# Query weights folded in another order, and queries ahead of the turn of the maxima

### What is the reference?

```python
# 4 batches of 256 rows, width 256; 16 heads, K=128, D_C=64, D_CQ=192, R=64
h = layernorm(x)
q_hk  = (h @ Wq.T).reshape(b, s, H, K)
q_big = einsum('bshk,hkq->bshq', q_hk, w_kc_q)
q_r   = einsum('bshq,hqr->bhsr', q_big, W_qr)
k_r   = einsum('bld,hdr->bhlr', kv_rope, W_kr)
attn  = softmax(einsum('bhsr,bhlr->bhsl', q_r, k_r))
ctx_c = einsum('bhsl,bld->bhsd', attn, kv_rope)
out   = einsum('bhsd,hkd->bshk', ctx_c, w_kc_kv).reshape(b, s, H*K) @ Wo.T
x = x + tanh(g_xattn) * out
x = x + tanh(g_ffn) * (layernorm(x) @ (weight * scale[:, None]).T + bias)
```

### What does the change do?

The product of a pair was (Wq' G) Wkr, with G = w_kc_q W_qr; it is now Wq' (G Wkr). The first product gives G turned, so that its halves lie on different partitions; the second multiplies it with the key weights; the third multiplies the query weights with that. The copy between the second and third product has 128 columns instead of 256. Loads of `wq` and `wkr` change places. From step 2 on, the queries are issued ahead of the turn of the maxima instead of behind it, and one stretch of filling matmuls (`lulls`) is 2 instead of 8 long.

```diff
@@ -252,9 +252,9 @@
             load(f1w[:], w_f1[0], f1w_in)
             load(x_sb[:, 0:2, :], x[:, 0:2, :], x_in[0])
             load(ident_sb[:], identity, ident_in)
+            load(wkr[:], w_kr[0], wkr_in)
+            load(kvp[:, 0:KV_1], kv_tables[:, 0:KV_1], kvp_in[0])
             load(wq[:], w_q[0], wq_in)
-            load(kvp[:, 0:KV_1], kv_tables[:, 0:KV_1], kvp_in[0])
-            load(wkr[:], w_kr[0], wkr_in)
             load(x_sb[:, 2:4, :], x[:, 2:4, :], x_in[1])
             load(kvp[:, KV_1:], kv_tables[:, KV_1:], kvp_in[1])
             load(x_sb[:, 4:, :], x[:, 4:, :], x_in[2])
...
@@ -280,14 +280,14 @@
 
 
             reload(f1w[:], w_f1[1], f1_done, 1, f1w_in)
-            reload(wq[:], w_q[1], f2_done, 1, wq_in)
-            reload(wkr[:], w_kr[1], f3_done, 1, wkr_in)
+            reload(wkr[:], w_kr[1], f2_done, 1, wkr_in)
+            reload(wq[:], w_q[1], f3_done, 1, wq_in)
             load(gate[:], gates.partition_broadcast(P), gate_in)
             copy_queries(0, 0)
             reload(f1w[:], w_f1[2], f1_done, 2, f1w_in)
             put_maxima(0, 0)
             copy_queries(0, 1)
-            reload(wq[:], w_q[2], f2_done, 2, wq_in)
+            reload(wkr[:], w_kr[2], f2_done, 2, wkr_in)
             copy_queries(0, 2)
 
             def step(p):
...
@@ -298,7 +298,7 @@
                     if is_at_most(p, NP - 2) or b + 3 < B:
                         copy_queries(p + (b + 3) // B, (b + 3) % B)
                     if b == 0 and is_at_most(p, NP - 3):
-                        reload(wkr[:], w_kr[p + 2], f3_done, p + 2, wkr_in)
+                        reload(wq[:], w_q[p + 2], f3_done, p + 2, wq_in)
                     if b == 0 and p >= 1:
                         reload(wo[:], w_o[p], nf_done, p, wo_in)
                     if p == 0 and b == 1:
...
@@ -309,7 +309,7 @@
                     if b == 1 and is_at_most(p, NP - 4):
                         reload(f1w[:], w_f1[p + 3], f1_done, p + 3, f1w_in)
                     if b == 2 and is_at_most(p, NP - 4):
-                        reload(wq[:], w_q[p + 3], f2_done, p + 3, wq_in)
+                        reload(wkr[:], w_kr[p + 3], f2_done, p + 3, wkr_in)
 
             for p in range(NP):
                 step(p)
...
@@ -410,9 +410,9 @@
                 wait(act, f1_done, p + 1)
                 nc.scalar.activation(g_sb[:], ps_w(p, 1)[:, 0:P], ACT.Copy).then_inc(g_set, 1)
 
-            def fold_mt(p):
+            def fold_gk(p):
                 wait(act, f2_done, p + 1)
-                nc.scalar.activation(mt_sb[:], ps_w(p, 2)[:, 0:DM], ACT.Copy).then_inc(mtsb_set, 1)
+                nc.scalar.activation(gk_sb[:], ps_w(p, 2)[:, 0:P], ACT.Copy).then_inc(gk_set, 1)
 
             def fold_m(p):
                 wait(act, f3_done, p + 1)
...
@@ -800,25 +800,25 @@
                 wait(pe, f1w_in, 16 * (p + 1))
                 kcq = f1w[:, 0:2 * 2 * K].rearrange("q (c h k) -> q c h k", c=2, h=2)
                 wqr = f1w[:, 2 * 2 * K:].rearrange("q (c h r) -> q c h r", c=2, h=2)
-                for h in range(2):
-                    for c in range(2):
-                        ins = mm(ps_w(p, 1)[:, R * h:R * h + R], kcq[:, c, h, :], wqr[:, c, h, :], c == 0, c == 1)
+                for c in range(2):
+                    for h in range(2):
+                        ins = mm(ps_w(p, 1)[R * h:R * h + R, 0:K], wqr[:, c, h, :], kcq[:, c, h, :], c == 0, c == 1)
                 ins.then_inc(f1_done, 1)
 
             def fold_2(p):
 
                 wait(pe, g_set, p + 1)
+                wait(pe, wkr_in, 16 * (p + 1))
+                mm(ps_w(p, 2)[:, 0:P], g_sb[:], wkr[:], True, True).then_inc(f2_done, 1)
+
+            def fold_3(p):
+
+                wait(pe, gk_set, p + 1)
                 wait(pe, wq_in, 16 * (p + 1))
-                for h in range(2):
-                    ins = mm(ps_w(p, 2)[R * h:R * h + R, 0:DM], g_sb[:, R * h:R * h + R], wq[:, h, :], True, True)
-                ins.then_inc(f2_done, 1)
-
-            def fold_3(p):
-
-                wait(pe, mtsb_set, p + 1)
-                wait(pe, wkr_in, 16 * (p + 1))
                 for c in range(IC):
-                    ins = mm(ps_w(p, 3)[:, P * c:P * c + P], mt_sb[:, P * c:P * c + P], wkr[:], True, True)
+                    for h in range(2):
+                        ins = mm(ps_w(p, 3)[:, P * c + DC * h:P * c + DC * h + DC], wq[:, h, P * c:P * c + P],
+                                 gk_sb[:, DC * h:DC * h + DC], True, True)
                 ins.then_inc(f3_done, 1)
 
             def fold_n(p):
...
@@ -1008,9 +1008,12 @@
                     p2, b2 = p + (b + 2) // B, (b + 2) % B
                     opening = is_opening(p, b)
                     g = 4 * p + b
+                    if g >= 2 and (is_at_most(p, NP - 2) or b + 3 < B):
+                        wait(pe, qlo_set, g + 3)
+                        queries(p + (b + 3) // B, (b + 3) % B)
                     if p == 0 and b in (1, 2):
                         pe.wait_ge(max_set, 2 * b + 3)
-                        lulls(4 * b, ps_s[:, 1, :])
+                        lulls((0, 4, 2)[b], ps_s[:, 1, :])
                     if looks_1:
                         turn_maxima(p1, b1)
                     if opening:
...
@@ -1020,9 +1023,9 @@
                         keys(3)
                     if p == 0 and b == 1:
                         scores_t(0, 1)
-                    if not opening and (is_at_most(p, NP - 2) or b + 3 < B):
+                    if g == 1:
                         wait(pe, qlo_set, g + 3)
-                        queries(p + (b + 3) // B, (b + 3) % B)
+                        queries(1, 0)
                     if looks_2 and not opening:
                         scores(p2, b2, 1)
                     if p == NP - 1 and b == B - 1:
```

More of the change, by code:

```diff
@@ L105, in flamingo_kernel @@
         g_sb = sb("g_sb", [P, P])
-        mt_sb = sb("mt_sb", [P, DM])
+        gk_sb = sb("gk_sb", [P, P])
         m_hi = sb("m_hi", [P, 2, IC, P], F32R)
@@ L196, in flamingo_kernel @@
             "ctt_done", "o_done", "xt2_done", "ffn_done"))
-        xthi_set, khi_set, g_set, mtsb_set, mhi_set, nhi_set = (sem(n) for n in (
-            "xthi_set", "khi_set", "g_set", "mtsb_set", "mhi_set", "nhi_set"))
+        xthi_set, khi_set, g_set, gk_set, mhi_set, nhi_set = (sem(n) for n in (
+            "xthi_set", "khi_set", "g_set", "gk_set", "mhi_set", "nhi_set"))
         qhi_set, phi_set, mxt_set = (sem(n) for n in ("qhi_set", "phi_set", "mxt_set"))
@@ L474, in exps @@
                     if is_at_most(p, NP - 3):
-                        fold_mt(p + 2)
+                        fold_gk(p + 2)
                     elif p == NP - 1:
@@ L496, in _ @@
             fold_g(0)
-            fold_mt(0)
+            fold_gk(0)
             turned_high(0)
@@ L505, in _ @@
             normalise(2)
-            fold_mt(1)
+            fold_gk(1)
             queries_high(0, 1)
@@ L869, in folded @@
                 if 1 <= b and 0 <= p <= NP - 3:
-                    wait(pe, (None, g_set, mtsb_set, mlo_set)[b], p + 3)
+                    wait(pe, (None, g_set, gk_set, mlo_set)[b], p + 3)
             def scores_t(p, b):
```

### Where does the old version spend its time?

One profiled execution on the slowest core, in us unless ns is written; L12 is line 12 of the kernel. 1 busy time (PEld: TensorE's weight loads), 2 busy tenths in 40 slices (PEclk: granted clock), 3 DMA queues, 4 the chain that ended last, 5 costly groups with the idle time before them and its releaser, 6 DMA issues.

```text
span 179.9 us, 4756 instructions
## 1 busy us (share of the span) xinstructions
PE 171.8 (95%) x1808; PEld 150.2 (83%) x1808; DVE 135.5 (75%) x313; ACT 124.3 (69%) x240; POOL 88.5 (49%) x70
## 2 busy tenths in 40 slices
PE   7989999999999999999999999988999999999992
PEld 5776778889889898898988988868768999999992
DVE  3699976887788778788788778877864587777863
ACT  3476798888888887888878888888797533333310
POOL 0387239745665486644665456655486421111220
PEclk9999999999999999999999999999999999999999
DMA  6963425428415434351632511321300000010003
GB/s 175 285 166 85 106 57 169 108 61 243 131 34 145 109 79 118 99 118 43 171 98 47 134 30 30 107 58 34 98 9 0 0 4 29 29 33 29 5 0 117
DMA packets 10278, 15.25 MB, mean 85 GB/s; under 512 B 1552, under 2 KB 5136, under 8 KB 10256
## 3 DMA queue, kind: packets, MB, share of 16 engines
q1 hardware_dynamic: 10256, 14.95, 30.8%
HBM read 9.63 MB, written 1.05 MB: 59 GB/s over the span
## 4 chain that ended last, share of the span: by engine, by line
PE 67%; DVE 22%; ACT 4%; DMA 3%; issue 2%; SPq 1%; DVEq 0%
PE ps_t L795 21%; PE ps_a L795 19%; PE ps_c L795 14%; DVE mx L637 9%; PE ps_s L795 7%; DVE q_hl L630 6%; PE ps_s L891 3%; DMA x_sb<-x_rows_dram 3%; PE ps_t L917 1%; SPq L250 1%; PE ps_s L917 1%; DVE stats L596 1%; ACT p_f L466 1%; DVE xt_lo L575 1%; PE ps_t L1074 1%
## 5 line engine op out<-in xcount | busy, mean ns | idle before, releaser
L387 POOL TENSOR_TENSOR p_lo<-p_f,p_hi 128x1024 f16<-128x1024 f32 x32 | 68.5, 2143 | 49.5 <-ACT p_hi L483 49.5
L637 DVE TENSOR_REDUCE mx<-ps_s 128x2 f32<-128x512 f32 x64 | 44.0, 690 | 15.6 <-PE ps_s L795 14.7
L466 ACT ACTIVATE p_f<-ps_t 128x1024 f32<-128x1024 f32 x32 | 32.8, 1024 | 11.2 <-PE ps_t L795 11.2
L483 ACT ACTIVATE p_hi<-ps_t 128x1024 f16<-128x1024 f32 x32 | 32.7, 1023 | 0.0
L430 ACT ACTIVATE q_hl<-ps_a 64x256 fp32r<-64x256 f32 x64 | 24.3, 379 | 7.5 <-PE ps_a L795 7.1
L795 PEld LDWEIGHTS ps_c<-v_hi,p_hi 128*128 128x128 f16 x256 | 23.7, 98 | 6.3 <-issue 3.7
L630 DVE TENSOR_TENSOR q_hl<-ps_a,q_hl 64x256 fp32r<-64x256 f32 x64 | 27.1, 423 | 1.7 <-ACT q_hl L430 0.4
L795 PE MATMUL ps_c<-v_hi,p_hi 128*128 128x65 f16 x256 | 26.9, 196 | 0.2 <-DVE cx L647 0.2
L795 PE MATMUL ps_c<-v_lo,p_hi 128*128 128x64 f16 x256 | 26.7, 193 | 0.0
L795 PE MATMUL ps_c<-v_hi,p_lo 128*128 128x65 f16 x256 | 26.7, 193 | 0.0
L795 PE MATMUL ps_t<-q_hl,k_hi 128*128 128x512 f32 x64 | 25.6, 400 | 0.0
(11 more groups left out here) (139 smaller groups left out, 377.6 us busy)
## 6 DMA issues: line engine op xcount, KB each, us to landing
q_hm<-q_hl SPq DMA_DIRECT2D x32, 128.0 KB, 2.3
wo<-w_o_dram SPq DMA_DIRECT2D x8, 320.0 KB, 2.9
f1w<-w_f_dram SPq DMA_DIRECT2D x8, 288.0 KB, 3.0
wq<-w_q_dram SPq DMA_DIRECT2D x8, 256.0 KB, 3.0
out_dram<-y SPq DMA_DIRECT2D x8, 128.0 KB, 1.7
x_sb<-x_rows_dram SPq DMA_DIRECT2D x2, 256.0 KB, 4.0
wkr<-w_kr_dram SPq DMA_DIRECT2D x8, 64.0 KB, 2.1
x_sb<-x_rows_dram SPq DMA_DIRECT2D x1, 512.0 KB, 6.4
```

What stands on the lines that cost most here:

```text
L387: nc.gpsimd.tensor_tensor(p_lo[:, b].rearrange("p j h s -> p (j h s)"), p_f32[:, b % 2, :], p_hi[:, b].rearrange("p j h s -> p (j h s)"), ...
L466: nc.scalar.activation(p_f32[:, b % 2, :], scores_t, ACT.Exp)
L483: nc.scalar.activation(p_hi[:, b].rearrange("p j h s -> p (j h s)"), scores_t, ACT.Exp).then_inc(phi_set, 1)
L637: nc.vector.tensor_reduce(mx[:, b, 2 * h:2 * h + 2], ps_s[:, h, :].rearrange("p (c l) -> p c l", c=SC), AX_X, ALU.max).then_inc(max_set, 1)
```

### How fast was the old version?

| what | value |
|---|---|
| time, median of 3 | 182.2 us (182.02 to 182.21) |
| profiled execution | 181.73 us, span 179.9 us |
| PE (TensorE matmuls) | 171.8 us, 95% of the span |
| DVE (VectorE) | 135.5 us, 75% |
| ACT (ScalarE) | 124.3 us, 69% |
| POOL (GpSimd) | 88.5 us, 49% |
| chain that ended last | PE 67%, DVE 22%, ACT 4%, DMA 3% |

### What did the forecast say?

The prediction took TensorE, busy 95% of the span, to bound the steady steps. 182.2 - 1.8 - 1.5 + 0.4 = 179.3 us, forecast as 179.6 us since saved product time may become waits; range 177.6 to 182.2 us.

### What happened to the run time?

The kernel now needs 1.5% less time.

The kernel after takes 179.73 us (median of 4 runs, 179.02 to 179.98) against 182.2 us, a ratio of 0.9849 with a 95% interval of 0.9807 to 0.9891. Timed once more, later, it was 179.01 us against 182.35 us, a ratio of 0.9848 (0.9804 to 0.9893). So it is faster by 1.5%: 2.5 us and 3.3 us by the medians, about 2.8 us by either ratio.

A forecast was written before the change was run, and what follows sets the result against it.

The forecast's parts named there:

- The products save 0.22 us a pair: Three weight products on TensorE, per pair of heads: estimated to fall from 1.86 us to 1.64 us together.
- 1.8 us over eight pairs: Weight products on TensorE: the 0.22 us saved a pair, counted for all eight pairs, 1.8 us in total.
- Nearly all on the engine that sets the end: Weight products: nearly all of the 1.8 us saving was claimed to fall on TensorE, taken to set the end.
- The queries ahead fill most of the turn's waits, 1.5 us: Turn of the maxima: queries put ahead fill most of its waits; 1.5 us counted, the next wait being close.
- The 2.8 us of waits: Waits of the turn of the maxima for the last reduction: 2.8 us in nine cases in 100 us.
- The opening gives back 0.4 us: Opening: longer first third product lies before the first queries and its query weights load later, losing about 0.4 us.
- The feared ring over ScalarE: Maxima copied before queries: high queries 0.3 to 0.5 us late, then low and next queries; 183.2 us if it sets steps.

### Why was the forecast right, and which of its steps failed?

The forecast was 179.6 us, within 177.6 to 182.2 us, and the time was 179.73 us. The sum behind it took 1.8 us off for shorter products and 1.5 us for the queries ahead, and put 0.4 us back for the opening. In the traces these were 0.9 us, 2.0 us (in other places than was meant) and 0.6 us. The errors made up for each other, so that the time came out within 0.2 us is in part luck; the way the two parts work together was not foreseen.

- **Main cause.** In the old order each step has a floor of 3.63 to 3.69 us, a ring of turn of the maxima (a TensorE transpose), queries, first scores, reduction on VectorE (0.69 us), low queries (0.85 us), second reduction (0.70 us) and the next turn. Putting the queries ahead of the turn breaks it; the shorter products then count. With the queries moved and the products left as they were, the kernel took 180.32 us against 182.31 us. With the new products and the queries left behind the turn it took 182.12 us, a ratio of 0.9976 (0.9949 to 1.0003), so nothing clear of noise. With most of the product matmuls left out for six of the eight pairs, the old order took 181.71 us and the new 174.6 us; TensorE had 0.9 us a pair less to do in both, and a pair became 0.11 us shorter in the old order and 0.90 us in the new.

- **"The products save 0.22 us a pair": right in size.** They were forecast at 0.58, 0.22 and 0.84 us and took 0.59, 0.22 and 0.84 us, against 0.84, 0.58 and 0.44 us before. The cost of the third, which now has fewer moving columns (64 instead of 128), rose from 0.44 to 0.84 us, since it has eight records in place of four, each with 128 stationary columns: 0.84 / 8 = 0.105 us a record, hardly less than the 0.44 / 4 = 0.11 us of the old ones with twice the moving columns. The Trainium skill, "TensorE: Matmul & The Clock Gate", section "LDWEIGHTS (loading the stationary operand)", puts a load at P / 1.2 ns with P the columns, an estimate of 107 ns for 128. The trace agrees with 105 ns a record.

- **"1.8 us over eight pairs": the term was too large.** Only the products of pairs 2 to 7 lie in full steps. There it is 0.21 to 0.22 us six times, 1.3 us at most. Between 38.7 and 112 us five pairs brought 0.9 us: the first of them took 14.83 us (14.89 us in a second trace of the same kernel), with one stall of 0.24 us before the transposed scores at 45.05 us. There the DMA engines were 90% busy and a copy of queries took 5.0 us to land (2.2 us in the median), so a late transfer is likely, but no run tested it. Those of pairs 0 and 1 lie in the opening, where TensorE fills time with idle matmuls.

- **"Nearly all on the engine that sets the end": wrong for the old order, right for the new.** TensorE was 95% busy and was still not what set each step. With the new products in the old order, the step of the second product was 3.63 us long (3.64 us before), although the product was 0.36 us shorter; the difference stood as a wait for VectorE's reduction. I had added the terms of the two parts as if each stood by itself.

- **"The queries ahead fill most of the turn's waits, 1.5 us": wrong in place, and too small in sum.** I meant the steady pairs. With the move alone a steady pair stayed at 14.81 us (14.82 us before). The move takes some 0.2 us of wait away, in the third product's step, and costs 0.06 us a step: from the last value matmul to the first transposed scores it was 91.95 to 93.05 us before and is 91.00 to 92.16 us after. The gain comes from two other places. Three steps after the last product took 11.03 us before and 9.64 us with the move alone, 1.4 us less; and the steps from the third turn of the maxima to the output product of pair 0 took 14.55 us before and 13.93 us with the move alone, 0.6 us less. The 2.8 us of waits behind the forecast were those of the weight loads, which overlap matmuls. The matmul of the turn itself waited 1.4 us in three cases between 40 and 140 us, and all three are those later steps. I read the sum of a long window as if it were spread evenly.

- **"The opening gives back 0.4 us": not shown to come from the longer third product or the later load.** After, the second turn of the maxima was at 21.66 us instead of 21.03 us, with 0.8 us of waiting for the second weights of the first product. But with the new products and loads in the old order it was at 21.07 us, without that wait, and with the queries moved and the old products and loads it was at 21.39 and 22.16 us in two traces, the later one with 1.1 us of the same wait. So the opening scatters by itself, by more than the 0.4 us. By 38.7 us the new order had made good what was lost in the trace of the kernel after (38.71 us before, 38.69 us after); a second trace of it had 39.05 us.

- **The feared ring over ScalarE** (maxima copy ahead of the high queries, low queries, next queries) exists, but sets one step only. From 120.11 to 123.64 us a step took 3.53 us instead of 3.05 us; there ScalarE also had a copy of 0.72 us for the last layer between the exponentials and the maxima. Elsewhere ScalarE itself waits for the turn, 6.6 us in 18 cases, and the chain does not pass through it. With product matmuls left out, three of five pairs took 13.7 us and the ring set no step of theirs; in one of 14.44 us the chain passed once through ScalarE.

### What carries over to other kernels?

Where an engine is 95% busy, look for a ring through a second engine before the matmuls are made shorter: its length is the sum of its pieces in the chain of waits, and it shows clean in the steps with the least work. If it is as long as the step, shorter work brings nothing until the order is changed, and a change of order may bring nothing where the work is as long as the ring; test the two apart and together. A sum of waits over a long window doesn't say where they lie: ask for the few longest before multiplying, and take the row of the matmuls rather than that of the weight loads that overlap them.

### What did the runs show of the hardware?

One of two matmuls on half the array (64 stationary, 256 moving columns, float32) took as long as both. This was the second product in the old order. The chain has 0.58 us for its two records when one matmul is left out and 0.58 us for all four, and from that product's start to the next turn it was 91.82 - 90.49 = 1.33 us and 91.97 - 90.65 = 1.32 us. GpSimd, whose result the next matmuls need, ends close by in both; but it is the same 0.58 and 0.59 us (31.55 to 32.13 us and 31.36 to 31.95 us) where GpSimd had ended before 28 us. The second matmul, on the other half of the columns, ran beside the first. The Trainium skill, "TensorEngine Tiling (Array Packing)", section "When to Use Tiling", has two-fold column tiling for a stationary free dimension of up to 64; this case agrees for the pair in which the halves differ. The new first product, whose matmuls change halves each time, moves twice the columns of the old in 0.59 us instead of 0.84 us.
